# Deform stencil: the matmuls of four placements interleaved by quarter of the image in two loops

**Profiler page.** How to read it: one execution, slowest core, us unless ns; L and a number is a source line. 1 busy time by engine, 2 the same in 40 slices (tenths; PEclk the granted TensorE clock), 3 DMA queues, 4 the chain that set the end, 5 groups by cost and what they waited for, 6 DMA issues and landing times.

```text
span 139.8 us, 6140 instructions; the slowest of 8 cores (137.8 to 139.8 us)
## 1 busy us (share of the span) xinstructions
PE 123.8 (89%) x2733; PEld 85.8 (61%) x2733; DVE 96.4 (69%) x225; ACT 72.0 (52%) x156; POOL 40.9 (29%) x51
## 2 busy tenths in 40 slices
PE   5989988998789988999999997978999999999910
PEld 5974746775657954622578565656688677676300
DVE  6478997798527676696596655864776582747862
ACT  4087887797777346531361374648006604498010
POOL 7567999557427000490000000000000000652000
PEclk9999999999999999999999999999999999999995
DMA  4897810000000000000000000000000110426002
GB/s 108 189 255 107 317 37 5 5 0 7 7 5 5 0 0 5 5 0 0 5 0 0 0 5 5 5 7 5 5 0 0 42 42 5 32 12 41 2 0 77
DMA packets 3786, 4.70 MB, mean 34 GB/s; under 512 B 1520, under 2 KB 2736, under 8 KB 3760
## 3 DMA queue, kind: packets, MB, share of 16 engines
q1 hardware_dynamic: 3760, 4.31, 14.8%
HBM read 3.52 MB, written 0.26 MB: 27 GB/s over the span
## 4 chain that ended last, share of the span: by engine, by line
PE 67%; DVE 13%; ACT 8%; POOL 5%; issue 4%; DVEq 0%; ACTq 0%
PE pair L1563 14%; PE pair L978 10%; PE pair L172 9%; PE pair L1206 4%; PE pair L1184 4%; PE pair L679 3%; PE pair L689 3%; POOL X L411 3%; ACT X L582 3%; ACT PT L600 2%; PE pair L1175 2%; POOL RK L403 2%; PE pair L1579 2%; PE pair L1237 2%; PE pair L969 2%
## 5 line engine op out<-in xcount | busy, mean ns | idle before, releaser
L1341 POOL TENSOR_TENSOR straight<-column,part_cols 128x512 f32<-128x512 f32 x2 | 2.6, 1277 | 58.4 <-DVE column L1403 56.9
L411 POOL TENSOR_TENSOR X<-X,mx 128x1024 f32<-128x1024 f32 (+1 forms) x10 | 15.5, 1558 | 6.6 <-DVE mx L488 6.6
L978 PE MATMUL pair<-xs,w1s 96*32 96x256 f32 (+1 forms) x216 | 15.9, 451 | 0.3 <-DVE xs L865 0.3
L1138 ACT ACTIVATE z<-pair,bias 128x138 f32<-128x138 f32 x32 | 9.4, 376 | 7.0 <-PE pair L1184 6.9
L172 PE MATMUL pair<-ident 128*128 128x128 f32 x98 | 12.7, 282 | 0.0
L978 PEld LDWEIGHTS pair<-xs,w1s 96*32 96x32 f32 x216 | 7.0, 110 | 9.2 <-issue 5.4
L484 DVE TENSOR_TENSOR X<-pair,table 128x1024 f32<-128x1024 f32 (+1 forms) x10 | 10.1, 1006 | 3.1 <-PE pair L679 2.6
L172 PEld LDWEIGHTS pair<-ident 128*128 128x128 f32 x98 | 11.5, 192 | 1.0 <-issue 0.8
L1563 PE MATMUL pair<-held_yd,w 32*32 32x512 f32 x128 | 11.6, 601 | 0.0
L600 ACT ACTIVATE PT<-pair 128x512 f32<-128x512 f32 x16 | 8.8, 595 | 4.3 <-PE pair L689 4.2
L1563 PE MATMUL pair<-held_xyd,w 32*32 32x512 f32 x160 | 10.6, 602 | 0.0
(11 more groups left out here) (189 smaller groups left out, 286.8 us busy)
## 6 DMA issues: line engine op xcount, KB each, us to landing
w3p<-in_w3p SPq DMA_DIRECT2D x1, 544.0 KB, 6.8
w3m<-in_w3m SPq DMA_DIRECT2D x1, 544.0 KB, 6.9
xw<-in_xw SPq DMA_DIRECT2D x2, 256.0 KB, 3.6
x<-in_x SPq DMA_DIRECT2D x1, 512.0 KB, 7.1
masks<-in_masks SPq DMA_DIRECT2D x1, 384.0 KB, 5.6
own<-x SPq DMA_DIRECT2D x8, 32.0 KB, 2.0
own_mask<-head_sig SPq DMA_DIRECT2D x8, 32.0 KB, 3.3
out<-y SPq DMA_DIRECT2D x2, 128.0 KB, 2.0
```

The costliest lines, as they stand in the source:

```text
L411: nc.gpsimd.tensor_tensor(groups(X[j % DEEP], w), groups(X[j % DEEP], w), spread_out(mx[j % DEEP], w), ALU.subtract)\
L978: last = nc.tensor.matmul(acc[half][g][C * b:C * b + C, columns], wts[:, 3 * g + row, :], xs[:, b, rows.start + row:rows.stop + row, :].re ...
L1138: nc.scalar.activation(dst, src, ACT.Prelu, bias=bias, alpha=SLOPE).then_inc(s["z_ready"], 1)
```

**Old kernel.**

| | us |
|---|---|
| time, median of 3 (lowest, highest) | 142.2 (141.64, 142.54) |
| profiled execution: its own time | 141.58 |
| span of its slowest core (all cores 137.8 to 139.8) | 139.8 |
| PE busy in it | 123.8 (89%) |
| DVE busy | 96.4 (69%) |
| ACT busy | 72.0 (52%) |
| line 1563 (placements) on the chain of waits from 105 us to the end | 55.4% of that stretch |
| first and last start of a matmul of line 1563 | 107.2 and 129.0 |
| granted TensorE clock, all of 107.2 to 129.6 | 1.00 |

**Computes.**

```python
def _deform_sample(xn, py, px):          # bilinear, four corners
    ...
    return corner(y0, x0, (1 - fy) * (1 - fx)) + corner(y0, x0 + 1, (1 - fy) * fx) \
         + corner(y0 + 1, x0, fy * (1 - fx)) + corner(y0 + 1, x0 + 1, fy * fx)

head = _conv3x3(x, w_head, b_head)
dx, dy, m = (head[:, :1], head[:, 1:2], head[:, 2:3])
mask = jax.nn.sigmoid(m)
dx = OFFSET_SCALE * jnp.tanh(dx)         # OFFSET_SCALE = 0.25
dy = OFFSET_SCALE * jnp.tanh(dy)
...
sampled = jax.vmap(_deform_sample)(x, py, px)
sampled = sampled * mask[:, None]
y = jnp.einsum('nckhw,ock->nohw', sampled, w_dcn.reshape(Cout, C, 9))
...                                      # group norm, relu
x = x + _L3_conv_ref(_gn(x), ...)
```

**Patch.** In the two loops of four rounds, `place` is replaced by `together`, which takes the same four placements and issues, for each quarter q, one matmul of each, instead of the four quarters of one placement and then those of the next. The two semaphore increments stay on the last matmul of their placement. Tiles, banks, weights and windows of every matmul are unchanged.

```diff
--- before.py
+++ after.py
@@ -1564,6 +1564,22 @@
                                         start=k == 0, stop=k == len(places) - 1)
             return last
 
+        def together(*placed):
+
+            for q in range(NQ):
+                for group, u, k in placed:
+                    places = UNITS[group]
+                    (r, c), _ = places[k]
+                    at = (r + PADR) * PW + c + PADC
+                    rows = tile_of(q + ROW_TILE[group, u])
+                    window = source[group, u][rows, at:at + ROWS * PW].rearrange("p (y x) -> p y x", x=PW)[:, :, 0:W]
+                    last = nc.tensor.matmul(bank(group, u)[tile_of(q + TURN[u]), :], wt[rows, UNIT_AT[group] + k, :], window,
+                                            start=k == 0, stop=k == len(places) - 1)
+                    if (group, u, k) == ("pixel", 0, 8) and q == NQ - 1:
+                        last.then_inc(s["pixel_done"], 1)
+                    if (group, u, k) == ("row", 1, 7) and q == NQ - 1:
+                        last.then_inc(s["row_done"], 1)
+
         def spread(which, u, to):
             for q in range(NQ):
                 part = tile_of(q)
@@ -1611,12 +1627,7 @@
         pe.wait_ge(s["xd1_copied"], 2)
         place("column", 1, 0)
         for k in range(4):
-            last = place("pixel", 0, 5 + k)
-            if k == 3:
-                last.then_inc(s["pixel_done"], 1)
-            place("pixel", 1, 2 + k)
-            for u in range(NCH):
-                place("column", u, 1 + k)
+            together(("pixel", 0, 5 + k), ("pixel", 1, 2 + k), ("column", 0, 1 + k), ("column", 1, 1 + k))
 
         pe.wait_ge(s["yd0_ready"], 1)
         place("row", 0, 0)
@@ -1659,12 +1670,7 @@
         pe.wait_ge(s["cross_ready"], 1)
         pe.wait_ge(s["cols_ready"], 2)
         for k in range(4):
-            place("row", 0, 3 + k)
-            last = place("row", 1, 4 + k)
-            if k == 3:
-                last.then_inc(s["row_done"], 1)
-            for u in range(NCH):
-                place("above", u, k)
+            together(("row", 0, 3 + k), ("row", 1, 4 + k), ("above", 0, k), ("above", 1, k))
         place("row", 0, 7).then_inc(s["row_done"], 1)
         for u in range(NCH):
             place("above", u, 4).then_inc(s["above_done"], 1)
```

**Outcome.** Slower: a run takes 0.68% more time than it did.

| | before | after |
|---|---|---|
| time, median of 5 (lowest, highest), us | 142.21 (141.64, 142.82) | 143.28 (142.95, 143.55) |
| ratio, 95% interval | | 1.0068 (1.0036 to 1.0100) |
| spans of the cores in the profiled execution, us | 137.8 to 139.8 | 138.6 to 141.2 |
| PE busy, slowest core, us | 123.8 | 124.9 |

The kernel became 0.7% slower: about 1.0 us, with an interval from 0.5 us (142.2 x 0.0036) to 1.4 us (142.2 x 0.0100).

What follows compares the result with a forecast made beforehand. The prediction took TensorE to bound the deform stencil. Edges +0.3, tanh +0.2 and row signal +0.2 us made +0.7 us, less about 0.3 us absorbed: +0.4 us, so 142.6 us, range 141.1 to 144.1.

Steps and rivals of the forecast that it cites:

- A set costs the same: Inside both deform loops on TensorE: sixteen matmuls still take 1.08 us, as row-group order and tile reuse distance are unchanged.
- my strongest way to a faster kernel: In both loops: four banks at once recover 0.2 us per set, 1.6 us less, 140.6 us; over 1% faster got 0.16.
- Tiles asked for again too soon stall the edges: Where loops meet placement order: tiles return after 7 matmuls, stalling up to 0.4 us at three edges; 0.3 us in all.
- The last head matmul comes 0.2 us later: First loop: it moves from place 4 to 13; tanh starts on it and the spread's weights wait for tanh, +0.2 us.
- Chunk 1's row signal comes 0.2 us later: Second loop: the second chunk's last row matmul moves from place 8 to 14; VectorE's side products wait for it, +0.2 us.
- Waits that are there already absorb 0.3 us: At the waits already in the kernel: they take up about 0.3 us of the added lateness, leaving +0.4 us.
- the sum before the absorption: Over both loops: edges 0.3 us, tanh 0.2 us and row signal 0.2 us together, +0.7 us.

**Why the prediction was right, and where it was not.**

I had forecast 142.6 us (141.1 to 144.1), no clear change but rather slower; measured were 143.28 us, 0.7% slower (ratio 1.0068, 1.0036 to 1.0100), in the range but 0.7 us above the single figure. The main cause: the interleaved order makes matmuls late where a loop is entered or left, and other engines wait for them; a set of sixteen matmuls inside a loop is not dearer. All lags below are medians of the 8 cores against the kernel before, counted from the first matmul of line 1563; "the last sums" are the last of the matmuls that add up the products at the end (`add_up`).

There are two losses. Interleaving the first loop alone moved the last sums by 0.30 us, the second alone by 0.38 us, both by 0.68 us. Behind the first loop the whole stream of matmuls is late, by 0.29 us on average in the set right behind it, and stays so. Behind the second loop it is one placement, the last row placement of chunk 0: its last matmul starts 0.44 us late with this loop alone interleaved (0.74 us with both), VectorE's side products of chunk 0 wait for it, and the upper products, the sums and the output for them. Delaying only that placement, in the old kernel with nothing interleaved, by 0.56 us made the last sums 0.59 us late and the kernel 0.7% slower (1.0067, 1.0039 to 1.0096).

Point by point, as the prediction put it:

- *A set costs the same, since neighbours differ only in column groups and banks.* Right. Within the changed first loop a tile's record comes back after 1.07 and 1.08 us, as before (1.08 us), and over the four sets of the second loop the average lag stays at 0.33 to 0.36 us. So my strongest way to a faster kernel, 1.6 us back from writing to four banks in turn, did not come about. The Trainium skill, "TensorEngine Tiling (Array Packing)", section "Restrictions and Gotchas", says that different row tiles can't access the same PSUM bank simultaneously. In the kernel before, the four row tiles of one placement, all into one bank (on different partitions of it), started within 0.05 us of each other, while each record lasts 0.59 us: they do run at the same time, and here the measurement decides. Whether that costs anything is not shown, as the new order does not end it: its matmuls of one bank follow each other by about 0.27 us (1.08 us / 4), and each is busy for longer than that.
- *Tiles asked for again too soon stall the edges, 0.3 us in all.* About the right size for the stream as a whole: 0.29 us of average lag in the set behind the first loop, 0.07 us in the last set of the second with that loop alone interleaved. (The late placement behind the second loop is an edge too; it comes under the row signal below.) There are four such edges, two entries and two exits, and not three. Nor is it one stall at each edge: with the first set of the first loop back in placement order the lag in the second set fell from 0.18 to 0.04 us, but behind the loop it was 0.21 us again, and the last sums gained only 0.06 us of 0.30. That seven matmuls between two uses of a tile are the reason was not shown by itself.
- *The last head matmul comes 0.2 us later, and with it tanh, which adds 0.2 us.* Mis-sized, and then not added. By the prediction's own 1.08 us for sixteen matmuls, the nine places from 4 to 13 are 0.61 us, not 0.2; tanh came 0.66 us later. Delaying its signal alone by 0.54 us, in the old kernel, cost only 0.10 us at the last sums. In the changed kernel tanh runs beside the lag of the matmuls and not on top of it. VectorE's copy of the column sums, on which TensorE waits for its next work, needs both; by way of tanh it could start 0.22 us late, by way of the matmuls 0.30 us late, and the later one counts. Taking tanh's way off that copy therefore gained nothing (still 0.30 us).
- *Chunk 1's row signal comes 0.2 us later and adds 0.2 us.* The right neighbourhood, the wrong matmul. The first side product, which waits for that signal, came 0.19 us late with the second loop alone interleaved. But the loss was decided by the third side product, which waits for chunk 0's last row placement behind the loop: 0.37 us late. The prediction had not looked at that placement, though its last tile is one that the interleaved order asks for again after seven matmuls. The four side products lay back to back before (1.42 us), which looks like slack for the later ones; the delay of 0.56 us that came out as 0.59 us showed that there is next to none.
- *Waits that are there already absorb 0.3 us.* This step failed. Before, TensorE waited 0.49 us for VectorE at the `upper` sums: such a wait absorbs lateness of TensorE's own matmuls, not lateness of the product it waits for. The `most` sums, which no late product held up, were 0.31 us late, the sums behind the products 0.68 us. This step took the sum from +0.7 to +0.4 us, and the last sums show +0.68 us.

The direction was right, and the measured time lies in the range. That the sum before the absorption, 0.7 us, is so near the 0.68 us of the last sums is in part luck: of its three terms, the 0.3 us of the edges was about right, the 0.2 us of tanh added nothing, and in place of the 0.2 us of the row signal stood 0.38 us by way of another matmul. The traces account for 0.68 us, where the ratio gives 0.97 us (142.2 x 0.0068); the rest lies inside the interval of 0.5 to 1.4 us, and no row shows it.

What stays open is why a tile that the interleaved order takes late stays late once the order is as it was. With one round of the second loop in placement order behind the interleaved ones the last sums were still 0.33 us late, with two 0.28 us, although a tile is busy only about 0.9 us of a set's 1.08 us (an estimate: twice the 0.43 to 0.46 us between the two records of a matmul).

**What to carry to other kernels.**

An order of independent matmuls that costs the same per round can still cost time at its ends: ask of every signal not only how far its matmul has moved in the order, but which tile of the array it needs and when that tile was last taken. Products that lie back to back on the waiting engine are no slack, if the last signal that they wait for comes just in time. And two late paths that end in one instruction don't add: only the later one counts, so removing the earlier one shows nothing. Compute for each path when it alone would let the instruction start (here +0.22 and +0.30 us) before choosing which to remove.

**What the runs showed that I had not expected.**

A tile's lateness lasts: each set of sixteen of the second loop that was put back in the old order gave back 0.05 us at the last sums, where 0.2 us of room per set had been expected.

The interleaved order leaves the four tiles of a placement out of step. The four matmuls of the placement right behind the first loop started within 0.13 us of each other before (9.04 to 9.17 us behind the first matmul of line 1563) and start over 0.79 us after (9.04 to 9.83 us). The first is on time; what waits for the last is late.

Matmuls on different tiles do overtake each other. TensorE, after, where the first loop is entered (L1563 are placements issued ahead of the loop, L1576 is the loop):

```profile
113.10 0.59 PE L1576 MATMUL pair<-pad,w 32*32 32x512 f32 x1
113.22 0.61 PE L1563 MATMUL pair<-held_xd,w 32*32 32x512 f32 x4
113.29 0.62 PE L1576 MATMUL pair<-held_xs,w 32*32 32x512 f32 x1
```

A matmul of the loop starts 0.12 us ahead of four records that stand before it in the program, the second passes of matmuls on other tiles. That is not the change's doing; the kernel before shows the same at the same place:

```profile
112.24 0.59 PE L1563 MATMUL pair<-pad,w 32*32 32x512 f32 x1
112.36 0.61 PE L1563 MATMUL pair<-held_xd,w 32*32 32x512 f32 x4
```

The Trainium skill, "TensorE: Matmul & The Clock Gate", section "Part 3: Packing small matmuls — row/col tiling", calls matmuls monotone in start and end, in the order of the program; for the starts of f32 matmuls with two passes these traces don't agree.
